# A decoder on one core: order of products, mask products, final sum and value runs in the third stage

**Trace summary.** The page is one execution under the profiler, slowest core; times in us unless marked ns, Lnnn a source line. Parts: engine busy times, 40 slices in busy tenths (PEclk is TensorE's granted clock), DMA queues, the critical chain, the costliest instruction groups (busy, mean ns, idle before and its releaser), DMA issues. The chain is left out here.

```text
span 3779.3 us, 124845 instructions
## 1 busy us (share of the span) xinstructions
PE 3614.2 (96%) x50565; PEld 2635.3 (70%) x50757; DVE 2785.0 (74%) x5266; ACT 2905.5 (77%) x5539; POOL 2588.6 (68%) x4812
## 2 busy tenths in 40 slices
PE   6989997999999999999999999999999999999996
PEld 4778874677677777776777767777667777777765
DVE  5834446788777877777777777778777787777874
ACT  4756664788888888888888888888888888888885
POOL 4622225777777777777777777777777777777773
PEclk9999999999999999999999999999999999999998
DMA  3000000000000000000000000000000000000001
GB/s 94 3 10 9 8 5 19 17 10 10 10 19 21 18 10 10 10 23 24 10 10 10 15 25 18 10 9 10 24 24 10 9 10 16 14 10 9 10 10 28
DMA packets 145046, 59.08 MB, mean 16 GB/s; under 512 B 116954, under 2 KB 139231, under 8 KB 144479
## 3 DMA queue, kind: packets, MB, share of 16 engines
q1 hardware_dynamic: 144478, 51.08, 5.5%
HBM read 23.95 MB, written 2.10 MB: 7 GB/s over the span
## 5 line engine op out<-in xcount | busy, mean ns | idle before, releaser
L1341 DVE TENSOR_TENSOR R<-bank,tables 128x1024 f32<-128x1024 f32 x768 | 919.5, 1218 | 243.0 <-ACT sq L1247 242.7
L1043 PE MATMUL bank<-WA,xcT 128*128 128x512 f32 x1536 | 694.5, 595 | 4.6 <-ACT xcT L1221 2.7
L1247 ACT ACTIVATE sq<-bank 128x512 f32<-128x512 f32 x768 | 459.3, 598 | 159.9 <-PE bank L1043 159.9
L1446 POOL TENSOR_TENSOR R<-R 128x512 f32<-128x512 f32 x384 | 481.1, 1275 | 0.0
L1043 PEld LDWEIGHTS bank<-WA,xcT 128*128 128x128 f32 x1536 | 277.2, 190 | 284.1 <-issue 190.8
L1221 ACT ACTIVATE qT<-bank 128x512 f32<-128x512 f32 x384 | 229.7, 598 | 286.9 <-PE bank L1125 286.9
L1356 DVE TENSOR_REDUCE ss<-sq 128x16 f32<-128x1024 f32 x384 | 444.3, 1198 | 4.4 <-ACT sq L1247 4.2
L1095 PE MATMUL bank<-WV,xcT 128*64 128x512 f32 x1536 | 414.2, 618 | 0.0
L1460 POOL TENSOR_TENSOR P<-P,rn 128x512 f32<-128x512 f32 x384 | 404.9, 1055 | 0.6 <-DVE P L1384 0.6
L1466 POOL TENSOR_TENSOR P<-P,inv_sum 128x512 f32<-128x512 f32 x384 | 403.1, 1050 | 0.8 <-DVE inv_sum L1396 0.8
L1187 PE MATMUL bank<-WO,OT 128*128 128x128 f32 x3072 | 396.8, 283 | 0.0
(11 more groups left out here) (157 smaller groups left out, 7818.2 us busy)
## 6 DMA issues: line engine op xcount, KB each, us to landing
WA<-in_wqkv SPq DMA_DIRECT2D x24, 256.0 KB, 2.9
ystat<-Y SPq DMA_DIRECT2D x192, 32.0 KB
ystat<-Y SPq DMA_DIRECT2D x384, 15.8 KB
ys<-Y SPq DMA_DIRECT2D x192, 32.0 KB
ys<-Y SPq DMA_DIRECT2D x384, 15.8 KB
WV<-in_wqkv SPq DMA_DIRECT2D x6, 512.0 KB, 3.7
WO<-in_wo SPq DMA_DIRECT2D x6, 512.0 KB, 4.4
X<-in_x SPq DMA_DIRECT2D x4, 512.0 KB, 5.1
```

Source lines behind the costliest of these rows:

```text
L1043: mm(b[QK_BANK[n, half]][:, :], m.xsT[:, k % 2, :], cols[:, half, :, :], start=True, stop=True)\
L1247: nc.scalar.activation(by_half[:, half, :, :], b[QK_BANK[n, half]][:, :].rearrange("p (h d) -> p h d", d=32), ACT.Square)\
L1341: tt(both, src.unsqueeze(1).to_broadcast([128, 2, 16, 32]), tab.unsqueeze(2).to_broadcast([128, 2, 16, 32]), ALU.mult).then_inc(s.rotated, 1)
L1446: tt(m.R[:, KEYS, 0, at], m.R[:, KEYS, 0, at], m.R[:, KEYS, 1, at], ALU.add).then_inc(s.k_added, 1)
```

**Old kernel.**

- time, median of 3 runs: 3785.52 us (3785.45 to 3789.49)
- profiled execution, its own time: 3781.1 us
- its span: 3779.3 us
- mean granted TensorE clock: 0.992
- TensorE products busy: 3614.2 us (96%)
- TensorE weight loads busy: 2635.3 us (70%)
- VectorE busy: 2785.0 us (74%)
- ScalarE busy: 2905.5 us (77%)
- GpSimd busy: 2588.6 us (68%)

**Reference program.**

```python
def attn_layer(x, Wqkv, qs, ksc, Wo):
    q, k, v = jnp.split(x @ Wqkv, 3, -1)          # 16 heads of 64
    q, k = l2norm(q) * qs, l2norm(k) * ksc
    q = q * cos * scale + rotate_half(q) * sin * scale
    k = k * cos / scale + rotate_half(k) * sin / scale
    sim = q @ k.T * 8, masked: only keys i-32..i of query i
    return softmax(sim) @ v @ Wo

for i in range(6):
    x = attn_layer(shift_tokens(x), ...) + x
    x = ffn_layer(shift_tokens(x), ...) + x       # layernorm, a * gelu(gate), W2
return x
...
x = x + local_transformer(layernorm(x))           # the outer residual
```

**Change tried.**

- TensorE multiplies queries' half 0, queries' half 1, keys' half 1, keys' half 0 (before: queries 0, keys 1, queries 1, keys 0); squares, rotary products and sums of squares follow that order.
- The mask is added to the score banks by four products with 64 x 64 of the identity (before two with 128 x 128).
- Both runs of values stand before the scores (before: one before the scores, one after the queries' transpositions); ScalarE's two copies of values stand together too.
- The final sum is made per tile in the last layer and stored four tiles at a time; `finish` is gone.

```diff
-def finish(nc, sem, m):
...
@@ sync
+            def store(n):
+
+                if n > 0 and n % STORED == 0:
+                    part = slice(n - STORED, n)
+                    sp.wait_ge(s.final, n)
+                    sp.dma_start(out[:, part, :], m.X[:, part, :]).then_inc(s.stored, 16)
...
@@ tensor, queries_keys
                     heads_in(t, k, QUERIES, 0)
+                    if filling(t, 7):
+                        at_least(pe, s.q_copied, 2 * t - 1)
+                    heads_in(t, k, QUERIES, 1)
                     at_least(pe, s.y, t - 6)
                     if filling(t, 7):
                         at_least(pe, s.rotated, 4 * t)
                     heads_in(t, k, KEYS, 1)
-                    if filling(t, 7):
-                        at_least(pe, s.q_copied, 2 * t - 1)
-                    heads_in(t, k, QUERIES, 1)
                     heads_in(t, k, KEYS, 0)
@@ tensor, scores
-                    for a in range(2):
-                        mm(S_BANK[a][:, :], m.identb[:, :], m.causalb[:, :], start=True, stop=False)
+                    crossed = ((0, 0), (1, 1), (0, 1), (1, 0))
+                    for a, bb in crossed:
+                        half = slice(64 * a, 64 * a + 64)
+                        mm(S_BANK[a][64 * bb:64 * bb + 64, :], m.identb[half, half], m.causalb[half, :],
+                           start=True, stop=False)
@@ tensor, turn
                 values(i, k, 1)
+                values(i, k, 0)
                 scores(i - 1, k - 1)
                 queries_turned(i, 0)
                 queries_turned(i, 1)
-                values(i, k, 0)
                 probs_turned(i - 3, k - 3, 0)
                 probs_turned(i - 3, k - 3, 1)
@@ scalar, turn
                 squares(i, QUERIES, 0, 0)
-                squares(i, KEYS, 1, 1)
-                squares(i, QUERIES, 1, 2)
+                squares(i, QUERIES, 1, 1)
+                squares(i, KEYS, 1, 2)
                 squares(i, KEYS, 0, 3)
...
                 values_out(i, k, 1)
+                values_out(i, k, 0)
                 normalised(i - 5, k - 5)
                 queries_out(i, k, 0)
                 queries_out(i, k, 1)
-                values_out(i, k, 0)
@@ vector, ff_added
                     tt(y, y, FF_OUT[:, 0:128], ALU.add).then_inc(s.y, 1)
+                    if layer(t) == DEPTH - 1:
+                        x = tile_of(m.X, t)
+                        dve.wait_ge(s.y, t + 1)
+                        tt(x, x, y, ALU.add).then_inc(s.final, 1)
@@ vector, turn
                 rotary(i, QUERIES, 0, 1)
+                rotary(i, QUERIES, 1, 2)
+                squares_summed(i, k, QUERIES)
                 statistics(i - 5, k - 5)
-                squares_summed(i, k, QUERIES)
                 squares_summed(i, k, KEYS)
-                rotary(i, QUERIES, 1, 3)
                 seeded(i, k)
```

More of the change, by code:

```diff
@@ L178, in build @@
         local(nc, sem, m)
-        finish(nc, sem, m)
 def setup(nc, sem, m):
@@ L889 @@
 QUERIES, KEYS = 0, 1
+STORED = 4
 FIRST, LAST = 0, 7
@@ L943, in local @@
     s.ff, s.gelu, s.h, s.w2, s.y = sem("local_ff"), sem("local_gelu"), sem("local_h"), sem("local_w2"), sem("local_y")
+    s.final, s.stored = sem("local_final"), sem("local_stored")
     held = sem("local_held")
@@ L950, in layer @@
         return t // TILES
+    out = m.out.rearrange("(t b) s d -> (b s) t d", b=2)
     with nc.Block() as block:
@@ L983, in turn @@
                 ff_input(i - 5, k - 5)
+                store(i - LAST - (N - TILES))
             layer_input(0, 0, 0)
@@ L1007, in _ @@
                     load_value_weights(sp, m, l + 1)
-            for i in range(N, N + 5):
+            for i in range(N, N + LAST + 1):
                 turn(i, i % 2, DEPTH)
+            sp.wait_ge(s.stored, 16 * (TILES // STORED))
         @block.tensor
@@ L1102, in scores @@
                     pe.wait_ge(s.k_copied, 2 * t + 2)
-                    for a in range(2):
-                        mm(S_BANK[a][:, :], m.identb[:, :], m.causalb[:, :], start=True, stop=False)
+                    crossed = ((0, 0), (1, 1), (0, 1), (1, 0))
[3 more added lines that the diff above has]
+                           start=True, stop=False)
                     for hp in range(PAIRS):
-                        for a, bb in ((0, 0), (1, 1), (0, 1), (1, 0)):
+                        for a, bb in crossed:
                             head, at = slice(64 * a, 64 * a + 64), hp * 128 + bb * 64
@@ L1243, in squares @@
                     act.wait_ge(s.qk, 4 * t + at + 1)
-                    if at < 2:
+                    if at % 2 == 0:
                         at_least(act, s.summed, 2 * t - 1 + n)
@@ L1354, in squares_summed @@
                 if inside(t, N):
-                    dve.wait_ge(s.squared, 4 * t + 3 + n)
+                    dve.wait_ge(s.squared, 4 * t + 2 + 2 * n)
                     nc.vector.tensor_reduce(m.ss[:, k % 2, 16 * n:16 * n + 16],
```

**Outcome.** The kernel now needs 1.7% less time.

The changed kernel takes 3721.39 us (median of 4 runs, 3719.3 to 3724.94) against 3786.34 us for the kernel before: ratio 0.9828, 95% interval [0.9811, 0.9845], so 65 us or 1.7% faster. The spans are 3715.8 us and 3779.3 us.

What follows compares the result with a forecast made beforehand. The prediction took TensorE's stream in the third stage as the bound. Gains of 20 us (mask and values), 18 us (queries' halves first) and 6 us (end) made 44 us, giving 3741 us; range 3705 to 3769 us.

Steps and rivals of the forecast that it cites:

- the mask: Third stage, TensorE: four quarter products in place of two full ones costing 0.54 us; gain estimated at 0.25 to 0.3 us per tile.
- the values' saving: Third stage, TensorE: both runs of values next to each other save one switch of about 0.1 us.
- the order of halves: Queries' halves first: VectorE does the second rotary product earlier, so TensorE's waits for it, 18.2 us in 34 times, nearly all go.
- the end: After the last tile: with only four tiles left to store, instead of the whole sum and 2 MB store, 6 us less.
- the wait for the bank: Probabilities' transpositions: TensorE newly waits some 0.3 to 0.45 us per tile for ScalarE's copy of the queries from the shared bank.
- TensorE sets the pace: Third stage, 192 tiles of about 16.2 us: TensorE is 96% busy, so what counts is what its stream gains or loses.
- The mask and the values together: Third stage, TensorE: of 0.4 us gained, some 0.1 us per tile stays after the new copy wait, about 20 us in all.
- The fear of a wait over 0.6 us behind a late ScalarE: Strongest way to slower: ScalarE reaches the queries' copy late, adding 0.2 us per tile; about 3800 us; chance of slower 0.07.

**Why the prediction was right, and where its sizes were off.**

The change made the kernel 65 us faster, 3721.39 us against 3786.34 us. The main cause is the mask: four products side by side on quarters of the array in place of two on the whole array. With the mask in two products again and all else as changed, the kernel took 3788.1 us, no faster than before; the mask alone is worth 66 us. The order of halves and the final sum gave 39 us more (3746.78 us with these two alone), and the values' new place took 41 us away (3680.45 us with the values apart again). The prediction was 3741 us, 44 us faster by its own sum, with a range that holds the result. Its main steps had the right sign, but every size was too small: four on the gain's side (the mask, the values' saving, the order of halves, the end), and one on the loss's (the wait for the bank).

- TensorE sets the pace, so only its stream counts. The runs bear this out: with the mask in two products again the turn grew by 0.36 us, and this is what two stretches of TensorE's timeline grew by; with the keys between the queries again VectorE waited 21.1 us for a transfer, nearly as much as the 24.3 us before, but TensorE waited only 2.8 us for VectorE, and the kernel lost 8 us.
- The mask was to give 0.25 to 0.3 us per tile. It gives 0.36 us: the turn is 16.04 us with it and 16.40 us without. The block from the mask's first product to the scores fell from 0.54 to 0.24 us, and the scores themselves take 0.06 us less, which the estimate had not seen. The block alone stayed within the estimate; the kernel before showed its size in its second stage, where the scores start 0.21 us after the same four products, while the prediction went by their modelled end of 0.41 us. On the switch, the Trainium skill, "TensorEngine Tiling (Array Packing)", section Key Properties, says that TensorE drains when the tiling mode changes, while different tiles of one mode work in parallel. By that rule the quarter products, in the mode of the scores, need one change less and run beside each other; the trace agrees on the second point, with four products in 0.24 us where two that start 0.23 us apart took 0.54 us. How much of the gain is the change of mode was not separated.
- The values next to each other were to save 0.1 us for a switch and to cost a new wait of 0.3 to 0.45 us, because without them the copy of the queries out of bank 7 is not done when the probabilities want that bank. The wait came in every turn, shown as 0.34 us of idle time of TensorE. In distances it is 0.47 us, 1.40 instead of 0.93 us for the probabilities' transpositions, and 0.53 us against the 0.87 us that they take with the values together and no wait. The prediction reckoned that the first half would cover 0.45 us of 0.8 us; it covered 0.47 us of 0.94 us, as the copy started 0.20 us after it, not 0.11 us, took 0.60 us, and the next transposition came 0.14 us later. With the values apart again the kernel took 3680.45 us, so this part costs 41 us, or 0.23 us a turn. The saving was mis-sized too: in a kernel that transposes and copies the queries' half of bank 7 first, the wait is gone, the time is 3624.98 us, and the values together gain 0.29 us a turn, not 0.1 us. On shared banks the Trainium skill, "TensorEngine Tiling (Array Packing)", section PSUM Bottleneck, warns that tiling speeds TensorE up but not the emptying of PSUM, so that the copy may become the limit; here a reordering that shortens the way between two users of a bank had that effect, with one copy of 0.60 us in the way in every turn.
- The mask and the values together were thus given 0.1 us a turn, about 20 us in all. Measured is 25 us (3746.78 us with both undone, 3721.39 us with both). That the two agree so well is in part luck: by the prediction's own terms what stays is 0.25 to 0.3, plus 0.1, less 0.3 to 0.45 us, so anything from -0.1 to +0.1 us, and it took the upper end. Measured are 0.36 and 0.29 less 0.53 us: a saving that was sized too small made up for a wait that was sized too small.
- Queries' halves first were to remove the 18 us in which TensorE waited for the rotary product. They do: with the mask and the values as before, no turn is over 16.35 us, where 37 turns were, 20.2 us above the median together. The undisturbed turn also fell by 0.04 us, 7 us in all, probably since the product had come just in time; that was left out of the sum. In the whole change the order counts less, 8 us (3729.22 us without it), probably as the values ahead of the scores give the rotary product time as well; by the turns alone 5.2 us of waits came back.
- The end was to be 6 us shorter. It is 8 us shorter, 33.6 instead of 41.7 us from the last head outputs on: the sum over all tiles is gone, and one store of 256 KB that lands 2.3 us after its issue is left.
- The fear of a wait over 0.6 us behind a late ScalarE did not come true: before the second copy of the queries ScalarE was idle for 0.28 us, waiting for TensorE.

The 20 us between 3741 and 3721 us are the terms that were sized too small: about 5 us for mask and values together, 13 us for the order of halves (38.9 us measured with the order and the final sum alone, of which 8 us are the end, against 18 us), 2 us at the end. Of the 13 us the traces place some 10: the turns were 28.3 us shorter in all. The other 3 us are no more than the spread of the runs.

**What to carry to other kernels.**

A product that only adds a bias to a bank is worth trying in the tiling mode of the products that follow it: here it then ran in parts beside each other, and the products behind it were 0.06 us shorter. Size such a step by the distance from start to start, as the end of a group of products is modelled. When work is moved out from between two users of one PSUM bank, first look at what it covered: the copy between the two users keeps its length, here 0.60 us. If it comes on the chain, turn the order of the halves so that the shared bank is emptied first, rather than give the move up: that took the kernel from 3721.39 us to 3624.98 us, while giving the move up took it only to 3680.45 us. In VectorE's fixed list of steps, what TensorE waits for goes ahead of what waits for a transfer: here 24.3 us of such waits of VectorE had made 18.2 us of waits of TensorE.

**What the runs showed of the hardware that was not expected.**

The scores' 64 instructions take 1.03 us to the next group behind a mask in 64 x 64 products and 1.09 to 1.10 us behind one in 128 x 128 products, though they are the same instructions. Four products of 64 x 64 x 512 in bf16 pass in 0.24 us, less than half of the 0.54 us of two products of 128 x 128 x 512. The trace of the kernel before held one record a turn for the mask where two were issued: 50565 products beside 50757 weight loads on its page, a difference of 192. It is a matter of that trace and not of the products: the changed kernel with the same two products put back has both records in each of the 192 turns.
